# A two-layer graph network on one core: bias adds on GpSimd in four pieces, and an earlier place for the rectified rows in the last block

**Profile.** How to read it: one execution, slowest core, us unless ns; L and a number is a source line. 1 busy time by engine, 2 the same in 40 slices (tenths; PEclk the granted TensorE clock), 3 DMA queues, 4 the chain that set the end, 5 groups by cost and what they waited for, 6 DMA issues and landing times.

```text
span 1970.1 us, 26583 instructions
## 1 busy us (share of the span) xinstructions
PE 1891.3 (96%) x8276; PEld 1541.6 (78%) x8276; DVE 1509.7 (77%) x2934; ACT 796.8 (40%) x1348; POOL 343.8 (17%) x304
## 2 busy tenths in 40 slices
PE   7899999999999999999999999999999996899999
PEld 5678778787787877878778787787877875688887
DVE  6886787867868778687786887868878684688886
ACT  4435343353533534434344353453534434233232
POOL 1101120211202112021120211201202112322220
PEclk9999999999999999999999999999999998899999
DMA  5301221312303113031130321303213024678874
GB/s 178 116 25 51 72 92 29 109 51 70 102 20 110 70 53 112 9 110 71 51 113 8 111 78 45 112 17 105 90 33 100 29 69 161 212 260 291 295 277 139
DMA packets 130659, 199.36 MB, mean 101 GB/s; under 512 B 8859, under 2 KB 49835, under 8 KB 130256
## 3 DMA queue, kind: packets, MB, share of 16 engines
q1 hardware_dynamic: 120870, 177.45, 27.1%
q0 software_dynamic: 9600, 20.51, 3.4%
q10 hardware_dynamic: 42, 0.02, 0.0%
HBM read 125.45 MB, written 83.46 MB: 106 GB/s over the span
## 4 chain that ended last, share of the span: by engine, by line
PE 64%; DVE 22%; issue 10%; ACT 2%; DMA 1%; DVEq 0%; POOL 0%; SPq 0%; POOLq 0%; ACTq 0%
PE out_bank L283 13%; PE out_bank L284 13%; PE out_bank L285 13%; DVE ht L900 8%; PE hid_bank L283 6%; PE hid_bank L285 6%; PE hid_bank L284 6%; DVE hid_lo L938 3%; PE sum_bank L1223 2%; DVE turned L908 2%; DVE g_lo L914 2%; PE sum_bank L1352 1%; PE hid_bank L1352 1%; DVE sum_bank L925 1%; DVE rows_xr L191 1%
## 5 line engine op out<-in xcount | busy, mean ns | idle before, releaser
L283 PE MATMUL out_bank<-w_hi,hid_hi 128*128 128x512 f32 x936 | 371.4, 397 | 34.2 <-DVE hid_lo L938 31.9
L283 PE MATMUL hid_bank<-g_hi,w_hi 128*128 128x512 f32 (+1 forms) x960 | 369.5, 385 | 1.4 <-DVE g_lo L930 0.7
L284 PE MATMUL hid_bank<-g_lo,w_hi 128*128 128x512 f32 (+1 forms) x960 | 369.4, 385 | 0.0
L285 PE MATMUL hid_bank<-g_hi,w_lo 128*128 128x512 f32 (+1 forms) x960 | 369.1, 384 | 0.0
L284 PE MATMUL out_bank<-w_lo,hid_hi 128*128 128x512 f32 x936 | 365.2, 390 | 0.0
L285 PE MATMUL out_bank<-w_hi,hid_lo 128*128 128x512 f32 x936 | 364.5, 389 | 0.0
L938 DVE TENSOR_TENSOR hid_lo<-hid_bank,hid_hi 128x512 fp32r<-128x512 f32 x236 | 161.7, 685 | 210.8 <-ACT hid_hi L750 169.1
L740 ACT ACTIVATE g_hi<-sum_bank 128x512 fp32r<-128x512 f32 x240 | 143.3, 599 | 267.8 <-DVE sum_bank L925 267.8
L283 PEld LDWEIGHTS out_bank<-w_hi,hid_hi 128*128 128x128 f32 x936 | 175.6, 188 | 93.5 <-DVE hid_lo L938 54.0
L746 ACT ACTIVATE hid_bank<-hid_bank,b_col 128x512 f32<-128x512 f32 x240 | 156.9, 654 | 192.4 <-PE hid_bank L285 191.9
L900 DVE STREAM_TRANSPOSE ht<-h 32x512 f32<-32x512 f32 x304 | 213.4, 702 | 4.6
(11 more groups left out here) (200 smaller groups left out, 2598.2 us busy)
## 6 DMA issues: line engine op xcount, KB each, us to landing
turned<-turned SPq DMA_DIRECT2D x20, 1024.0 KB, 8.7
h<-in_x SPq DMA_DIRECT2D x19, 1024.0 KB, 5.3
res<-in_x SPq DMA_DIRECT2D x19, 1024.0 KB, 5.3
normed<-hn SPq DMA_DIRECT2D x19, 1024.0 KB, 4.3
mid<-res SPq DMA_DIRECT2D x19, 1024.0 KB, 4.3
turned<-turned SPq DMA_DIRECT2D x76, 256.0 KB, 4.1
res<-mid SPq DMA_DIRECT2D x19, 1024.0 KB, 5.6
out<-res SPq DMA_DIRECT2D x19, 1024.0 KB, 9.3
```

Of the source, the lines that this page charges most:

```text
L283: pe.matmul(bank, s_hi, m_hi, start=start, stop=False)
L284: pe.matmul(bank, s_hi, m_lo, start=False, stop=False)
L285: return pe.matmul(bank, s_lo, m_hi, start=False, stop=stop)
```

**Timings so far.**

| | before |
|---|---|
| median of 3 runs | 1972.5 us (1968.82 to 1972.86) |
| the profiled execution | 1971.6 us, span 1970.1 us |
| PE busy | 1891.3 us (96%) |
| VectorE busy | 1509.7 us (77%) |
| ScalarE busy | 796.8 us (40%) |
| GpSimd busy | 343.8 us (17%) |
| chain that ended last | PE 64%, DVE 22%, issue 10%, ACT 2%, DMA 1% |
| DMA | 199.36 MB, mean 101 GB/s |

**Computes.**

```python
h = maximum(layernorm(x), 0)
out = h @ W_self + b_self                                # layer 0
for r in range(3):
    agg = segment_sum(h[src] * (edge_type == r), dst)
    out += maximum((h + agg) @ W1[r] + b1[r], 0) @ W2[r] + b2[r]
x = x + out

h = maximum(layernorm(x), 0)                             # layer 1
deg = 1 + segment_sum(1, dst); dinv = rsqrt(deg)
agg = segment_sum((h @ W_gcn)[src] * dinv[src] * dinv[dst], dst)   # with self loops
x = x + (agg + b_gcn) @ W_dense + b_dense
```

**Change tried.** residual and finish on GpSimd were one instruction over 128 x 2048 each; they become four over 128 x 512, each with its own signal, and finish waits for the rectified rows piece by piece. The evacuation on VectorE waits for each biased piece by itself. In the last block (more_blocks is false) ScalarE rectifies the rows of the block in front behind hidden step one instead of step six, and VectorE transposes them behind step three instead of step seven.

```diff
--- before.py
+++ after.py
@@ -490,7 +490,7 @@
 
                         sp.wait_ge(outs.ready, J * (b + 2))
                         sp.dma_start(normed_blocks[b], hn[:, :, :]).then_inc(normed_out, 16)
-                        sp.wait_ge(finished, b + 1)
+                        sp.wait_ge(finished, J * (b + 1))
                         sp.dma_start(mid_blocks[b], res[:, :, :]).then_inc(stored, 16)
                         sp.wait_ge(stored, 16 * (b + 1))
 
@@ -648,15 +648,15 @@
 
                         pool.wait_ge(res_in, 16 * (b + 1))
                         pool.wait_ge(biases_copied, 1)
-                        pool.tensor_tensor(res[:, :, :], res[:, :, :],
-                                           bias[:, :].unsqueeze(1).to_broadcast([P, J, D]), ALU.add).then_inc(biased, 1)
+                        for j in range(J):
+                            pool.tensor_tensor(res[:, j, :], res[:, j, :], bias[:, :], ALU.add).then_inc(biased, 1)
 
                     def finish(b):
 
-                        pool.wait_ge(outs.ready, J * (b + 2))
                         pool.wait_ge(biases_copied, 2)
-                        pool.tensor_tensor(res[:, :, :], res[:, :, :],
-                                           bias2[:, :].unsqueeze(1).to_broadcast([P, J, D]), ALU.add).then_inc(finished, 1)
+                        for j in range(J):
+                            pool.wait_ge(outs.ready, J * (b + 1) + j + 1)
+                            pool.tensor_tensor(res[:, j, :], res[:, j, :], bias2[:, :], ALU.add).then_inc(finished, 1)
 
                     gather(0, True)
                     gather(1)
@@ -749,8 +749,15 @@
                             act.wait_ge(c_done, J * (n + 1))
                         act.activation(late_hi[s % KC] if late else hid_hi[s % 2][:, :], z, ACT.Copy).then_inc(z_high, 1)
 
+                    def normed_rows(b):
+                        act.wait_ge(normed_out, 16 * (b + 1))
+                        act.wait_ge(turned_made, J * (b + 1))
+                        outs.relu_on_scalar(act, b, hn, res)
+
                     def body(b, more_blocks, head=False):
                         hidden(b, 1)
+                        if not more_blocks:
+                            normed_rows(b - 1)
                         if head:
                             act.wait_ge(tables_done, 1)
                             high_part(act, 3)
@@ -778,10 +785,8 @@
                         hidden(b, 6)
                         if head:
                             high_part(act, 6)
-                        else:
-                            act.wait_ge(normed_out, 16 * b)
-                            act.wait_ge(turned_made, J * b)
-                            outs.relu_on_scalar(act, b - 1, hn, res)
+                        elif more_blocks:
+                            normed_rows(b - 1)
                         hidden(b, 7)
                         if more_blocks:
                             rows.stats_on_scalar(act, R * (b + 1))
@@ -939,8 +944,8 @@
                             .then_inc(hid_ready, 1)
 
                     def evacuate_late(b):
-                        dve.wait_ge(biased, b + 1)
                         for j in range(len(TAIL)):
+                            dve.wait_ge(biased, J * b + j + 1)
                             if j == 0:
                                 dve.wait_ge(fuse_high, 1)
                                 dve.tensor_tensor(gt_lo[:, :, :], gt_whole[:, :, :], gt_hi[:, :, :].bitcast(F32), ALU.subtract)\
@@ -978,6 +983,9 @@
                         stats(R * b + 2)
                         hidden(b, 3)
                         rows.split_on_vector(dve, R * b + 2)
+                        if not more_blocks:
+                            dve.wait_ge(turned_out, 16 * Q * b)
+                            turn_normed(b - 1, hn, turned, range(J))
                         if head:
                             low_part(dve, 4)
                         if more_blocks:
@@ -998,9 +1006,6 @@
                         if more_blocks:
                             turn(b + 1, SQUARES[0:7])
                         hidden(b, 7)
-                        if not more_blocks:
-                            dve.wait_ge(turned_out, 16 * Q * b)
-                            turn_normed(b - 1, hn, turned, range(J))
                         if head:
                             one_hot(hot_p, iota_p, P, prt).then_inc(hots_ready, 1)
                         if more_blocks:
```

**Effect.** Faster: a run takes 2.7% less time than it did.

| | before | after |
|---|---|---|
| median | 1971.4 us (4 runs) | 1918.1 us (1917.0 to 1920.8, 4 runs) |
| ratio | | 0.9733, 95% interval 0.9716 to 0.975 |
| span of the profiled execution | 1970.1 us | 1916.9 us |
| VectorE busy | 1509.7 us | 1466.1 us |
| GpSimd busy | 343.8 us | 372.5 us |

A forecast was written before the change was run, and what follows sets the result against it. PE, busy 96% of the span, was taken as the bound, so only its idle places counted. Last block -13 us, clock -3 us and earlier transposes and rectify +1 to 2 us summed to -14.5 us: 1958 us, range 1953 to 1965.

The forecast's parts named there:

- The looped blocks are unchanged: 18 looped full blocks: finish and residual on GpSimd lie off the path, so no time is gained there.
- Cutting in four only brings signals some microseconds forward: GpSimd's finish and residual adds in full blocks: four pieces only give earlier signals, with no gain counted.
- The last block: Last block of layer 0: earlier rectify lets loads run under hidden products, dense_lo wait goes, -13 us.
- The two small terms of that block: Granted clock dips less after the wait, -3 us; earlier transposes and rectify delay VectorE and ScalarE, +1 to 2 us.

**Why the prediction was wrong.**

**The main cause.** Of the 53.3 us, about 41 come from the full blocks (53.3 less the 12.3 of the last block alone; 39.6 us were timed over 17 of the 18 blocks): GpSimd's add of the first bias to res ran beside VectorE's subtraction g_lo<-ht,g_hi, both of whose inputs are in SBUF, and the subtraction waited until GpSimd's instruction was over. In the kernel before, the first pair of them took 5.17 us beside the 4.61 us add and the second pair, behind it, 1.27 us. With that add left whole but put behind the subtractions, and nothing else changed, each subtraction took 684 ns in the mean instead of 1561 and the kernel 1932.3 us instead of 1971.0. The change shortens the wait in two ways: the add in four pieces lets VectorE in between pieces, and finish (the add of the second bias), which in four pieces starts with the first rectified piece, ends sooner, so that the first add begins 1.82 us ahead of the subtractions in the mean and not 0.55. TensorE's weight loads then waited 9.3 us for VectorE's hid_lo, not 54.0.

The Trainium skill's page "SBUF — State Buffer", section "Who interferes with whom", says that "A DVE instruction with two SBUF inputs contends with a GpSimd instruction that reads SBUF"; its section "SBUF: two separate sides" adds that the one that starts first has the shared ports for its whole instruction and the other is blocked. By that rule the traces agree: 1561 ns with two SBUF inputs, 685 to 691 ns for the same width with one in PSUM, 684 ns once GpSimd's add was out of the way, and no gain at all from two pieces, where two subtractions waited out both.

**"The looped blocks are unchanged": wrong.** This was the step that failed. The prediction put the two adds on GpSimd off the path, counted only the signals that they give, and so put their worth at nothing in the 18 looped blocks. An instruction can hold another engine up without any signal between them. Each full block went from 81.12 to 78.79 us, 39.6 us over 17 blocks. The group was in the profile of the kernel before: four kinds of subtraction and addition of the same width on VectorE, three at 685 to 691 ns and one at 1561, with no idle time ahead of it, and the chain that ended last ran on VectorE for 22% of the span.

**"Cutting in four only brings signals some microseconds forward": wrong, and so was the worth of those microseconds.** The cut of the first add alone gave 29.0 us, and finish in pieces alone gave 29.5 us, although PE and VectorE wait for nothing that finish signals. The gains of the two do not add up in full (about 41 us for both): either makes the same wait shorter. With the pieces and the new last block kept but the waits piece by piece taken away the kernel took 1935.3 us and not 1918.1.

**The last block: right in its mechanism.** The prediction said that the loads for the fused weight would go under the hidden products, PE's 11.9 us wait for dense_lo would go, and the first aggregate of layer 1 would come 13 us sooner. The wait is gone, the stretch from the last gather of layer 0 to that aggregate fell from 75.00 to 61.54 us, and with this order alone the kernel took 1958.6 us, 12.3 us less, where the sum had 14.5. That the forecast of 1958 us is so near this time is partly luck: the kernel before took 1971.0 us beside it, 1.5 less than the sum started from.

**The two small terms of that block: off, against each other.** 3 us were forecast from a granted clock that dips less, and 1 to 2 us lost to the earlier transposes and rectify. PE's 48 products of the fused weight did run at the full clock, all 0.23 us apart, where the first third of them had been 0.43 apart before, and took 11.0 us and not 13.9. But they were not what the first aggregate waited for: in both kernels it began 0.1 us behind VectorE's split of the gathered rows, and PE stood 4.0 us ahead of it instead of 2.6. So the 3 us of the clock did not reach the path there. Layer 1 behind it took 279.8 us before and 280.2 after. The granted clock fell there in the changed kernel too (0.91 in 1620 to 1640 us and 0.83 in 1640 to 1660), around PE's waits of 4.0 and 4.6 us. And the early transposes cost nothing that can be seen: PE's last layer-0 product started 46.3 us behind the mark of the last gather before (1661.56 and 1615.27) and 46.2 us after (1621.37 and 1575.16).

**The range.** Its low end was 1953 us. Nothing in the sum allowed for a gain outside the last block, so the range held the doubts about one block out of twenty.

**What to carry to other kernels.**

Compare the mean time of instructions of one operation and shape by where their operands lie; one that takes twice its sisters' time with no idle ahead of it may be held by another engine, and the timeline of GpSimd beside it says by what. That nobody waits for an add on GpSimd does not make it free: ask which VectorE instructions with two SBUF inputs run beside it. Moving the first add whole behind them gave more here (38.6 us) than cutting it in four where it stood (29.0 us); where an add is cut, count the pieces against the VectorE instructions that they meet, as two pieces against two subtractions gave nothing.

**What the runs showed of the hardware.**

- GpSimd is held up in turn: four pieces of the residual add took 5.03 us when no subtraction met them and 5.95 us when some did. VectorE gets in between two pieces, and the next piece waits for it.
- Cutting costs GpSimd little: 4.61 us in one instruction of 128x2048, 5.04 us in four of 128x512.
- One-input transposes and subtractions with a PSUM input are not held. In the kernel before, VectorE's transposes of 32x512 took 702 ns in the mean alone and 701 beside GpSimd's adds, and the subtraction hid_lo, with one input in PSUM, 684 ns and 692.
- A VectorE instruction with one SBUF tile (and a column value) as input can be held too. rows_select, a comparison of node_iota with a column, took 0.70 us where it met the end of finish and 0.49 elsewhere. With finish later and in pieces (the run without the waits piece by piece) it took 1.12 us in 18 of its 60 times. In both kernels each one that was held ended 0.28 to 0.29 us behind GpSimd's instruction. The Trainium skill's page "SBUF — State Buffer", section "Who interferes with whom", counts `tensor_scalar` among the operations that can take the shared ports, when their operands allow it; by that rule the traces agree, with 552 ns in the mean before, 487 ns where finish ended sooner and 677 ns where it ended later.
